# Softmax attention: row sums from a column of ones beside v, and one 114-column stretch of the bank for each map

### Which function is being tuned?

```python
a = softmax(q @ k.T * scale)      # for each head, or for each of a head's two maps
mix = a @ v                       # diff: a1 @ v - lam * (a2 @ v), then a norm of each head
out = h + mix @ Wo
```

### What does the change do?

The tile `vz` now has 32 columns for each head of v: the 16 features, a column of ones, and 15 columns of zeros. One product of it with a map therefore gives the mix in 16 rows and the sum in the next. Each of a round's four turns writes a 114-column stretch of `po` of its own, four maps in the four 32-row quarters, and the products with the separate column of ones are gone. ScalarE copies four stretches (456 columns) instead of three (342), TensorE transposes four back instead of three, and VectorE finds mix and sum of a map beside each other, at a stride of 32. The mixes come out in another order of the heads, and the rows of the output weights are put into that order on the host.

```diff
-        one = c.sb(st, ph + "_one", [P, 2 * QUARTER - 1])
-        vz = c.sb(st, ph + "_vz", [P, 2, G, 2 * s.kv + 1, DH])
+        vz = c.sb(st, ph + "_vz", [P, 2, G, s.kv, QUARTER])
-        mixed = c.sb(st, ph + "_mixed", [P, 3 * T])
+        mixed = c.sb(st, ph + "_mixed", [P, 4 * T])
...
                     for quarter in range(4):
                         rows = slice(QUARTER * quarter, QUARTER * (quarter + 1))
                         head = 8 * (m0 if s.differential else part) + 2 * quarter + i
-                        v = 2 * (head // (H // s.kv)) + 1 - i
-                        pe.matmul(po[rows, 0, part * T:(part + 1) * T],
-                                  vz[:T, parity, j, v:v + 2, :].rearrange("p a d -> p (a d)"),
-                                  pt[:T, n % 2, 4 * x + quarter, :], start=x == 0, stop=False)
-                    for quarter in range(4):
-                        rows = slice(QUARTER * quarter, QUARTER * (quarter + 1))
-                        last = pe.matmul(po[rows, 0, 2 * T:3 * T], one[:T, QUARTER - 1 - x:2 * QUARTER - 1 - x],
-                                         pt[:T, n % 2, 4 * x + quarter, :], start=False, stop=x == 3)
+                        last = pe.matmul(po[rows, 0, x * T:(x + 1) * T],
+                                         vz[:T, parity, j, head // (H // s.kv), :],
+                                         pt[:T, n % 2, 4 * x + quarter, :], start=True, stop=True)
                     if x == 3:
                         last.then_inc(mix_sum, 1)
 
                 def back(r):
 
                     pe.wait_ge(mix_kept, r + 1)
-                    for part in range(3):
-                        last = pe.transpose(po[:T, 0, part * P:(part + 1) * P], mixed[:, part * T:(part + 1) * T],
+                    for x in range(4):
+                        last = pe.transpose(po[:T, 0, x * P:(x + 1) * P], mixed[:, x * T:(x + 1) * T],
                                             c.ident[:])
                     last.then_inc(back_sum, 1)
...
                 def keep_mix(r):
                     act.wait_ge(mix_sum, r + 3)
-                    act.activation(mixed[:], po[:, 0, :3 * T], ACT.Copy).then_inc(mix_kept, 1)
+                    act.activation(mixed[:], po[:, 0, :N], ACT.Copy).then_inc(mix_kept, 1)
...
                 start(0)
-                dve.memset(vz[:], 0.0)
-                dve.memset(one[:], 0.0)
+                dve.memset(vz[:, :, :, :, DH:DH + 1], 1.0)
+                dve.memset(vz[:, :, :, :, DH + 1:QUARTER], 0.0)
...
-                prep.after(dve.memset(one[:, QUARTER - 1:QUARTER], 1.0))
...
                 def divide(link, r, parity, n):
                     j, m0 = at(n)
-                    sums = po[:T, 0, 2 * P:3 * P].rearrange("p (r x) -> p r x", r=4)[:, :, 0:4]
-                    sums = sums.rearrange("p r (i a) -> p a r i", i=2) if s.differential else \
-                        sums.rearrange("p r (a i) -> p a r i", i=2)
+                    mixes = po[:T, 0, :].rearrange("p (n d) -> p n d", d=QUARTER)
                     dve.wait_ge(back_sum, r + 1)
-                    link.after(dve.reciprocal(inverse[:T, :].rearrange("p (a r i) -> p a r i", a=2, r=4), sums))
+                    link.after(dve.reciprocal(inverse[:T, :].unsqueeze(2), mixes[:, :, DH:DH + 1]))
                     if s.differential:
-                        link.after(dve.tensor_scalar(inverse[:T, NX // 2:], inverse[:T, NX // 2:],
-                                                     neglam[:T, 0:1], None, ALU.mult))
+                        second = inverse[:T, :].rearrange("p (i a r) -> p i a r", i=2, a=2)[:, :, 1, :]
+                        link.after(dve.tensor_scalar(second, second, neglam[:T, 0:1], None, ALU.mult))
                     out = o[:T, parity, j, :].rearrange("p (h d) -> p h d", d=DH) if not s.differential else two[:T]
-                    last = dve.tensor_tensor(out, po[:T, 0, 0:D].rearrange("p (x d) -> p x d", d=DH),
+                    last = dve.tensor_tensor(out, mixes[:, :, 0:DH],
                                              inverse[:T, :].unsqueeze(2).to_broadcast([T, NX, DH]), ALU.mult)
                     last.then_inc(mix_ready, 1)
                     if s.differential:
                         dve.wait_ge(mix_ready, r + 2)
+                        maps_of = two[:T].rearrange("p (i a r) d -> p i a (r d)", i=2, a=2)
                         last = dve.tensor_tensor(
-                            o[:T, parity, j, m0 * P:(m0 + 1) * P].rearrange("p (h d) -> p h d", d=DH),
-                            two[:T, 0:NX // 2, :], two[:T, NX // 2:, :], ALU.add)
+                            o[:T, parity, j, m0 * P:(m0 + 1) * P].rearrange("p (i x) -> p i x", i=2),
+                            maps_of[:, :, 0, :], maps_of[:, :, 1, :], ALU.add)
                     return last
...
-                            dst = vz[:T, parity, j, 1:2 * s.kv:2, :]
+                            dst = vz[:T, parity, j, :, 0:DH]
...
+    mixes = [8 * a + 2 * r + i for a in range(2) for i in range(2) for r in range(4)]
+
+    def by_mixes(w):
+
+        return w.T.reshape(H, DH, D)[mixes].reshape(D, D)
...
+    t["tern_wo"] = matrix(by_mixes(x["L1_attn_w_o"]))
...
+    t["gqa_wq"], t["gqa_wo"] = matrix(x["L1_ffn_wq"].T), matrix(by_mixes(x["L1_ffn_wo"]))
...
+    t["diff_wo"] = matrix(by_mixes(x["L3_attn_Wo"]))
```

More of the change, by code:

```diff
@@ L2964, in layouts @@
     t["top1_w2"] = matrices(x["L0_ffn_w2"])
+    mixes = [8 * a + 2 * r + i for a in range(2) for i in range(2) for r in range(4)]
+    def by_mixes(w):
+        return w.T.reshape(H, DH, D)[mixes].reshape(D, D)
+    for n in "qkv":
+        t[f"tern_w{n}"] = matrix(x[f"L1_attn_w_{n}"].T)
+    t["tern_wo"] = matrix(by_mixes(x["L1_attn_w_o"]))
     for n in "qkvo":
-        t[f"tern_w{n}"] = matrix(x[f"L1_attn_w_{n}"].T)
         t[f"tern_s{n}"] = np.reshape(x[f"L1_attn_s_{n}"], (1,))
@@ L2969, in layouts @@
     t["tern_bq"], t["tern_bk"] = (x[f"L1_attn_b_{n}"].reshape(KD, P).T for n in "qk")
-    t["gqa_wq"], t["gqa_wo"] = (matrix(x[f"L1_ffn_w{n}"].T) for n in "qo")
+    t["gqa_wq"], t["gqa_wo"] = matrix(x["L1_ffn_wq"].T), matrix(by_mixes(x["L1_ffn_wo"]))
     t["gqa_wk"] = matrix(np.repeat(x["L1_ffn_wk"].reshape(4, DH, D), H // 4, axis=0).reshape(D, D).T)
@@ L2977, in layouts @@
     t["top2_w"] = x["L1_ffn_expert_w"].transpose(2, 0, 1).reshape(KD, P, E * D).transpose(1, 0, 2)
-    for n in "qkvo":
+    for n in "qkv":
         t[f"diff_w{n}"] = matrix(x[f"L3_attn_W{n}"].T)
+    t["diff_wo"] = matrix(by_mixes(x["L3_attn_Wo"]))
     for n in ("q1", "k1", "q2", "k2"):
```

### Where does the old version spend its time?

How to read it: one execution, slowest core, us unless ns; L and a number is a source line. 1 busy time by engine, 2 the same in 40 slices (tenths; PEclk the granted TensorE clock), 3 DMA queues, 4 the chain that set the end, 5 groups by cost and what they waited for, 6 DMA issues and landing times. The chain is left out here.

```text
span 4130.6 us, 71063 instructions
## 1 busy us (share of the span) xinstructions
PE 3320.3 (80%) x27382; PEld 2533.9 (61%) x27382; DVE 2768.9 (67%) x5034; ACT 1738.3 (42%) x2409; POOL 696.7 (17%) x511
## 2 busy tenths in 40 slices
PE   7899999538856997997794898975678888636997
PEld 4577777538854775766572555544546666536996
DVE  2677776437755775676665878776769888775553
ACT  0576675124423554553002343435646555402442
POOL 0000000144442000001002555450011000011010
PEclk9999998569987998998897999998989999857998
DMA  2000000145621000000001000000000000000001
GB/s 68 14 1 1 1 1 1 59 155 197 199 94 28 2 2 9 2 2 21 1 0 41 1 1 0 0 1 0 0 11 2 2 2 2 1 0 26 10 5 37
DMA packets 47156, 103.08 MB, mean 25 GB/s; under 512 B 12809, under 2 KB 31993, under 8 KB 40697
## 3 DMA queue, kind: packets, MB, share of 16 engines
q1 hardware_dynamic: 38926, 83.94, 6.1%
q0 software_dynamic: 7904, 13.29, 1.1%
q10 hardware_dynamic: 88, 2.52, 0.2%
HBM read 80.69 MB, written 19.01 MB: 24 GB/s over the span
## 5 line engine op out<-in xcount | busy, mean ns | idle before, releaser
L2390 POOL TENSOR_TENSOR gla_taken<-gla_state,gla_qt 128x456 f32<-128x456 f32 x256 | 278.5, 1100 | 276.1 <-DVE gla_state L2621 191.9
L2621 DVE TENSOR_TENSOR_SCAN gla_state<-gla_at,gla_ps 128x460 f32<-128x460 f32 x256 | 267.5, 1094 | 27.8 <-DVE gla_rows L2577 8.0
L2458 PE MATMUL gla_po<-gla_taken,gla_place 128*128 128x456 f32 x512 | 240.1, 552 | 0.0
L2449 PEld LDWEIGHTS gla_ps<-ident,gla_wide 115*128 115x128 f32 x1024 | 115.9, 143 | 152.8 <-issue 84.1
L491 PE MATMUL rff_pa<-rff_cosines 128*114 128x114 f32 x1024 | 200.2, 278 | 4.9 <-ACT rff_cosines L563 4.9
L2039 PE MATMUL top_py<-top_w,top_zt 128*114 x768 | 180.1, 397 | 23.1 <-DVE top_w L2055 23.1
L1318 PE MATMUL xmoe_py<-xmoe_w,xmoe_inner 128*114 128x256 f32 x1536 | 192.5, 281 | 1.2 <-DVE xmoe_inner L1346 1.2
L1318 PEld LDWEIGHTS xmoe_py<-xmoe_w,xmoe_inner 128*114 128x114 f32 x1536 | 189.2, 176 | 4.9 <-issue 1.2
L557 ACT ACTIVATE rff_size<-rff_less,rff_br 128x912 f32<-128x912 f32 x128 | 134.4, 1050 | 137.2 <-DVE rff_less L646 136.4
L491 PE MATMUL rff_pa<-rff_sines 128*114 128x114 f32 x1024 | 190.8, 269 | 0.0
L2449 PE MATMUL gla_ps<-ident,gla_wide 115*128 115x115 f32 x1024 | 148.7, 268 | 50.2 <-DVE gla_state L2621 43.7
(11 more groups left out here) (591 smaller groups left out, 8693.7 us busy)
## 6 DMA issues: line engine op xcount, KB each, us to landing
blocks_w<-in_top_w SPq DMA_DIRECT2D x44, 1024.0 KB, 6.7
top_xd<-first_zero SPq DMA_DIRECT2D x1, 5632.0 KB, 18.4
blocks_x<-top_xd SPq DMA_DIRECT2D x22, 256.0 KB, 4.3
top_yd<-blocks_y POOLq DMA_DIRECT2D x22, 256.0 KB, 4.2
xmoe_w<-in_xmoe_w SPq DMA_DIRECT2D x16, 256.0 KB, 2.8
out<-resid SPq DMA_DIRECT2D x1, 3648.0 KB
patches<-in_patches SPq DMA_DIRECT2D x8, 444.0 KB, 3.3
blocks_b<-in_top_b SPq DMA_DIRECT2D x22, 128.0 KB, 3.6
```

What stands on the lines that cost most here:

```text
L2390: pool.tensor_tensor(taken[:, w % 4], state[:, w % 4, :, 1:], qt[:, q, w // DH], ALU.mult).then_inc(taken_ready, 1)
L2449: last = pe.transpose(ps[:, w % 4, j * L:(j + 1) * L], wide[:L, w % 4, j, :], c.ident[:L, :L])
L2458: pe.matmul(po[:, m, :N], place[:, e, :], taken[:, w % 4].rearrange("p j t -> p (j t)"), start=e == 0, stop=e == DH - 1).then_inc(o_sum, 1)
L2621: dve.tensor_tensor_scan(state[:, w % 4].rearrange("p j t -> p (j t)"), at[:, q, w // DH].rearrange("p j t -> p (j t)"), ps[:, w % 4, :G * ...
```

### How fast was the old version?

| | |
|---|---|
| median of 3 executions | 4130.9 us (4124.1 to 4137.62) |
| profiled execution, its own time | 4132.17 us |
| span of its profile | 4130.6 us, 71063 instructions |
| TensorE (PE) busy | 3320.3 us (80%) |
| VectorE (DVE) busy | 2768.9 us (67%) |
| ScalarE (ACT) busy | 1738.3 us (42%) |
| rounds of `tern` | from about 1298 to 1576 us |
| rounds of `gqa` | from about 1625 to 1912 us |
| rounds of `diff` | from about 3054 to 3588 us |

### What happened to the run time?

Faster: a run takes 0.97% less time than it did.

The changed kernel takes 4094.12 us (median of 5; 4089.99 to 4102.07) against 4137.62 us for the kernel before (median of 5, the three executions above among them): 43.5 us less, a ratio of 0.9903 with a 95% interval of 0.9881 to 0.9925. It is faster, inside the predicted range (4048 to 4098) but 4 us from its upper end, by less than the 59 us of the sum. Against the median of the 14 later executions of the kernel before, 4136.21 us, it is 42.1 us.

What follows compares the result with a forecast made beforehand. TensorE was taken to bound the first two phases, TensorE and VectorE by turns the third; 19 + 19 + 21 = 59 us off 4130.9 gave 4072 us, between 4048 and 4098.

Steps and rivals of the forecast that it cites:

- the 59 us of the sum: Whole kernel: 19 us in each of the first two phases plus 21 us in the third, off 4130.9 us.
- the net of a round: TensorE, each round: 0.8 us of sums' products removed, about 0.15 us added for a fourth transpose, net 0.65 us.
- nearly all of it: First two phases, TensorE-bound: of 21 us net saved in each, 19 us each would come out.
- the clock: All three phases: granted clock 0.12 lower would cost about 130 us, ending near 4200 us; chance of slower 0.03.
- the third phase: Bound turns between VectorE and TensorE; only rounds where VectorE waits for TensorE gain: 21 us of 42 us.
- 28 waits of VectorE: Third phase: output-step and v-step waits, 14 places each, shrink by up to 0.65 us a place, 18 us.
- the scores' waits: Third phase: VectorE's waits for the scores would shrink by a little more, beyond the 18 us.

### Why was the prediction right, and where its sum was off?

**The main cause.** The sums no longer cost products of their own: half of the mixing products are gone, 0.78 us of TensorE in a round, and a fourth transpose back takes 0.11 us of it. With each mixing product made twice and all else of the change kept, the kernel took 4149.32 us instead of 4094.12 us; that is 55 us, more than the 43.5 us of the gain. The fourth stretch by itself (a third more to copy, one transpose more, in the kernel before) cost 13 us, 4149.28 against 4136.21 us. 55 less 13 is 42 us, which is the whole gain within the 5 us or so to which each of these times is known, and the new layout saves nothing besides that shows.

**Right: the net of a round.** The prediction put it at 0.65 us of TensorE, read from the distance between the starts of two sets of products, 0.20 us, and not from their busy times. Rounds that TensorE paces in the first two phases became 0.67 to 0.78 us shorter. Had the busy time of the sums' line been taken off (105 us in the third phase alone, 203 us in all three), the removed work would have been put twice as high as 0.8 us in 128 rounds, 102 us: a product is in the trace as two records of 0.26 us each, but the eight records of a set start within 0.20 us. The Trainium skill, page "TensorEngine Tiling (Array Packing)", section "Key Properties" under "Tiling Modes", says that tiles of the array work independently and can run in parallel. These products into four 32-row quarters agree: the 32 records of a round take 0.99 us, and eight full-width ones over as many columns, the transposes of two turns, take 0.94 us.

**Wrong: "nearly all of it" in the first two phases (the plain and the causal attention), 19 us each.** They gave 12.4 and 8.1 us. The step that failed was to let the busy shares of a whole stretch (TensorE 93%, VectorE 72% in the first and 70% in the second) say who paces every round of it. Three rounds of four are TensorE's. In the fourth, at the border between two groups of four sequences, VectorE finishes the output of one group, takes its statistics and normalizes the tokens of the next, and TensorE waits for those: 1.79 us at one such border before and 2.58 us after, longer by what the mix had become shorter. In the trace this wait had been there all along, 9.6 and 9.0 us in five places of each phase.

**Right in kind, wrong in place: the clock.** The prediction named a fall of the granted clock by 0.12 over all three phases as the strongest way to lose. It fell by 0.01 to 0.03, and not everywhere: it went from 1.00 to 0.50 for 3.4 us behind the longer wait, so that the steps after it took 4.46 instead of 2.82 us, and the fourth round of the causal attention grew from 9.84 to 11.41 us (medians). The Trainium skill, page "TensorE: Matmul & The Clock Gate", section "HAM oscillation — how this bites in real kernels", describes this pattern for a loop that waits for a DMA: a wait in every turn, and a slow clock to pay for in each. This case agrees in part, with shorter waits and for VectorE: in the causal attention the clock fell behind all five of these waits (2.6 us), where it had fallen behind one (1.8 us), but in the plain attention behind three of five as long (2.7 us), where it had fallen behind two (1.9 us).

**The test of both.** With VectorE's normalization and statistics moved away from the border in the kernel before and in the changed one, the waits are gone and the clock stays up at these borders; the change is then worth 17.9 and 16.2 us in the two phases, and 54 us in all (4106.09 to 4051.72 us) instead of 43.5. The move takes away wait and fall together, so their shares of the loss are told apart only by the trace. The ten waits of the two phases grew by 7.8 us, 0.78 each. The time at the lower clock grew by 20.6 us (from 17.0 to 37.6), which at the 1.5 to 1.65 us that a fall of 3.4 us cost is an estimated 9 to 10 us. The two together are about the 17.5 us by which 19 + 19 was too high.

**Mis-sized the other way: the third phase (the differential attention), 21 us.** It gave 31.0 us, and 24.7 us in the two kernels with VectorE's work moved, which have the same third phase. The prediction counted on 0.65 us less in each of 28 waits of VectorE, 18 us, and a little more from the scores' waits. The waits for the output step fell from 20.8 to 8.3 us and those for the v step from 19.6 to 7.8 us, 24 us in all, so 0.87 us in each. The scores' waits did not shrink, they grew from 10.1 to 11.5 us. The rest came from a wait that the sum did not name, that of the division for the transposed mixes, which fell from 10.8 to 4.0 us. Why a wait shrank by more than a round's 0.65 us was not tested. Of the eight rounds of a group in that phase four became 0.77 to 0.97 us shorter; the rest gained less, the third became 0.73 us longer, and TensorE's wait for VectorE's normalized heads there grew from 25.3 to 31.4 us in seven places. That this is the same mechanism as at the borders of the first two phases is read from the trace; it was not tested.

The errors partly cancelled, which is luck: 19 + 19 + 21 = 59 us were forecast, 12.4 + 8.1 + 31.0 = 51.5 us stand in the profiled stretches, and 43.5 us between the medians. The two profiled executions were only 35.3 us apart: 16 of their 51.5 us were lost again in code that the change does not touch, whose length differed by up to 10 us between profiles in one stretch alone. No cause is given for it.

### What carries over to other kernels?

A denominator that is a sum over the same contraction can ride along as one more column of the stationary operand: the sums' own products disappear. Here the stationary tile was 32 columns wide before and after, and a set of products kept its pace, so the column itself cost nothing; its price was the fourth stretch to copy and transpose. When work is taken from the engine that paces a pipeline, ask it round by round, not by the share of the stretch: where another engine's chain sets a round's end, the saving becomes a longer wait. And a longer wait of TensorE can cost more than it holds, because the clock may fall behind it; move the other engine's late work out of that round first, and the saving comes through.

### What did the runs show that was not expected?

The fourth transpose and the larger copy by themselves, put into the kernel before, some 0.11 us a round, cost the causal attention (`gqa`) 6.8 us where 3 were expected: its fourth round, the one with the border between two groups, grew from 9.84 to 11.40 us, with the clock at the lower level for 17.1 us of the stretch instead of 6.8, although TensorE had more work there and not less. TensorE's waits for the normalized tokens were as long as before (8.9 us in five places against 9.0). So in `gqa` the clock fell behind one of the five waits of up to 1.8 us in the kernel before, behind three with the additions, behind all five of up to 2.6 us in the changed kernel, and at none of these borders once the wait was gone. In the plain attention it fell behind two and three of five. The length of the wait alone does not say whether the clock falls; what decides it no run here shows.

Moving VectorE's normalization and statistics out of the border was worth 30 us in the kernel before (4136.21 to 4106.09), where the waits that it removes summed to 18.6 us in the first two phases. The clock's falls went with them: these phases had 17.0 us at the lower level before the move and none after it, five falls of 3.4 us at 1.5 to 1.65 us each, an estimated 8 us.
